# Weight folding made beside the first routing, combination and q, k, v projections in one stage, value products by single units

## The diff under test

Folding leaves `combine`. Its loads are issued at the end of SP's work in `project_out`; PE's 96 matmuls stand first in PE's work of `route_tokens`; the copies, rotations and high parts are ACT's there, ahead of the exponential, and the low parts POOL's; SP stores both to DRAM (1.5 MB and 0.5 MB) and waits for them at the end of that block. The joint stage loads them back.

`combine` and `project_qkv` become `combine_and_project`, a loop of 21 steps in which every engine does in step j the fetched tiles 2j and 2j+1 (adds), the turned pair i = j-2 and the unit m = j-5. Only three chunks of `x2_T` are kept. The norm is applied by ACT (scale and bias, the shift made by DVE), the low part of the rotated half is made by POOL, between its fetches; the values of two tiles are copied at once. `got` holds 12 tiles.

In attention an AV takes one unit (`GROUP = 1`), and three constants of the planner are changed.

```diff
+            fold["load"](sp)
+        @block.gpsimd
+        def _(pool):
+            fold["zeros"](pool)
...
+        @block.sync
+        def _(sp):
+            fold["store"](sp)
+        @block.gpsimd
+        def _(pool):
+            fold["lows"](pool)
         @block.tensor
         def _(pe):
+            fold["tensor"](pe)
...
+            fold["scalar"](act)
...
+    def scalar(act):
+        act.wait_ge(folded, 1)
         for w in range(2):
             for c in range(DH):
+                act.activation(full[:, w, c, :].rearrange("p (r h d) -> p r h d", r=2, h=NH),
+                               k.psum[:, w, c * D:(c + 1) * D].rearrange("p (h r d) -> p r h d", h=NH, r=2), ACT.Copy)
+        act.activation(full[:, 2, :, :], k.psum[:, 2, :].rearrange("p (c n) -> p c n", c=DH), ACT.Copy).then_inc(copied, 1)
+        act.wait_ge(copied, 1)
+        act.activation(wfold[:, HIGH, :, :, :], full[:, :, :, :], ACT.Copy).then_inc(high, 1)
         for w in range(2):
             for c in range(DH):
                 src = full[:, w, c, P:].rearrange("p (i j) -> p i j", j=2)
                 dst = rot[:, w, c, :].rearrange("p (i j) -> p i j", j=2)
+                act.activation(dst[:, :, 0], src[:, :, 1], ACT.Copy, scale=-1.0)
+                last = act.activation(dst[:, :, 1], src[:, :, 0], ACT.Copy)
         last.then_inc(turned, 1)
         act.wait_ge(turned, 1)
+        act.activation(wrot[:, HIGH, :, :, :], rot[:, :, :, :], ACT.Copy).then_inc(high, 1)
+    def lows(pool):
+        pool.wait_ge(high, 1)
+        pool.tensor_tensor(wfold[:, LOW, :, :, :], full[:, :, :, :], wfold[:, HIGH, :, :, :].bitcast(F32), ALU.subtract).then_inc(low, 1)
+        pool.wait_ge(high, 2)
+        pool.tensor_tensor(wrot[:, LOW, :, :, :], rot[:, :, :, :], wrot[:, HIGH, :, :, :].bitcast(F32), ALU.subtract).then_inc(low, 1)
+    def store(sp):
+        sp.wait_ge(low, 1)
+        sp.dma_start(a["fold_parts"], wfold[:, :, :, :, :].rearrange("p s w h d -> p (s w h d)").bitcast(F32)).then_inc(k.fold_saved, 16)
+        sp.wait_ge(low, 2)
+        sp.dma_start(a["rot_parts"], wrot[:, :, :, :, :].rearrange("p s w h d -> p (s w h d)").bitcast(F32)).then_inc(k.fold_saved, 16)
+        sp.wait_ge(k.fold_saved, 32)
...
+def combine_and_project(nc, k, a):
+    R = 12
+    XR = 3
+    TURN, QKV = 2, 5
...
+            sp.wait_ge(k.fold_saved, 32)
+            sp.dma_start(k.wfold[:, :, :, :, :].rearrange("p s w h d -> p (s w h d)").bitcast(F32), a["fold_parts"]).then_inc(fold_in, 16)
+            sp.dma_start(k.wrot[:, :, :, :, :].rearrange("p s w h d -> p (s w h d)").bitcast(F32), a["rot_parts"]).then_inc(fold_in, 16)
...
+            def low_rot(m):
+                pool.wait_ge(high[ROT], m + 1)
+                pool.tensor_tensor(parts[:, ROT, m % 2, LOW, :], rest[:, m % 2, :], parts[:, ROT, m % 2, HIGH, :].bitcast(F32),
+                                   ALU.subtract).then_inc(low[ROT], 1)
+            pool.wait_ge(k.take_ready, 1)
+            for n in range(R):
+                gather(n)
+            pool.memset(k.v[:, :, :, HD:HD + 1], 1.0).then_inc(v_ones, 1)
+            for j in range(NU + QKV):
+                if j > QKV:
+                    low_rot(j - QKV - 1)
+                for n in (2 * j + R, 2 * j + R + 1):
+                    if n < NT:
+                        gather(n)
+            low_rot(NU - 1)
...
+            for j in range(TURN, NU + QKV):
+                i, m = j - TURN, j - QKV
+                if m == 0:
+                    pe.wait_ge(fold_in, 32)
+                if m >= 0:
+                    plain(m)
+                    rotated(m)
+                if i < NPAIR:
+                    turn(i)
+                if m >= 0:
+                    values(m)
...
+            def apply(g):
+                act.wait_ge(shifted, g + 1)
+                for n in range(g * LNG, (g + 1) * LNG):
+                    last = act.activation(k.stream[:, n, :], k.stream[:, n, :], ACT.Identity, bias=shift[:, n:n + 1], scale=k.rstd[:, n:n + 1])
+                last.then_inc(k.ln_sems[4], 1)
...
+            for j in range(NU + QKV):
+                i, m, g = j - TURN, j - QKV, j // 2 - 1
+                if j % 2 == 0 and 0 <= g < NG_LN:
+                    norm.root(act, g)
+                if m >= 1:
+                    high_part(m - 1, ROT)
+                if j % 2 == 0 and 0 <= g < NG_LN:
+                    apply(g)
+                if m >= 0:
+                    high_part(m, PLAIN)
+                if 0 <= i < NPAIR:
+                    turn(i)
+                if m >= 0:
+                    v_copy(m)
+            high_part(NU - 1, ROT)
...
+            def rope(m):
+                c = m // 2
+                if m % 2 == 0:
+                    dve.wait_ge(t_in[c % 2], 16 * 2 * (c // 2 + 1))
+                dve.wait_ge(projected[ROT], m + 1)
+                if m >= 2:
...
+            def invert(g):
+                _, _, root, inv, _ = k.ln_sems
+                tiles = slice(g * LNG, (g + 1) * LNG)
+                dve.wait_ge(root, NT // LNG * norm.turn + g + 1)
+                dve.reciprocal(k.rstd[:, tiles], k.rstd[:, tiles]).then_inc(inv, 1)
+                dve.wait_ge(inv, NT // LNG * norm.turn + g + 1)
+                dve.scalar_tensor_tensor(shift[:, tiles], k.moments[:, tiles, 0], -1.0, k.rstd[:, tiles], ALU.mult, ALU.mult).then_inc(shifted, 1)
...
+            for j in range(NU + QKV):
+                i, m, g = j - TURN, j - QKV, j // 2 - 1
+                if j % 2 == 0 and 0 <= g < NG_LN:
+                    invert(g)
+                if 2 * j < NT:
+                    for c in range(K_MOE):
+                        add(2 * j, c)
+                        add(2 * j + 1, c)
+                if m >= 0:
+                    low_part(m)
+                    rope(m)
+                if 0 <= i < NPAIR:
+                    turn(i)
+                if j % 2 and 2 * j < NT:
+                    dve.wait_ge(added, 2 * j + 2)
+                    norm.stats(dve, j // 2)
...
+GROUP = 1
...
-    SEEN, SOON = 80, 200
-    LATENCY, LANDED, CLOSE, REACT = 270, 6000, 900, 2500
+    SEEN, SOON = 80, 100
+    LATENCY, LANDED, CLOSE, REACT = 270, 6000, 900, 1000
...
-        if 4 * av + 3 < st and (4 * av + 3) in exped:
-            n, qc, kt = units[2 * av]
+        last_exp = 2 * GROUP * (av + 1) - 1
+        if last_exp < st and last_exp in exped:
+            n, qc, kt = units[GROUP * av]
             if kt or not any(w[1] == "OCOPY" for w in to_act):
-                ready = max(exped[4 * av + 3], o_copied if kt == 0 else 0) + SEEN
-                can.append((max(pe, ready, max(half)), pe + REACT - 100 * (st // 2 - 2 * av - 2), "AV", av))
+                ready = max(exped[last_exp], o_copied if kt == 0 else 0) + SEEN
+                can.append((max(pe, ready, max(half)), pe + REACT - 300 * (st // 2 - GROUP * av - 2), "AV", av))
...
-                pe.wait_ge(taken, slots["ST", 4 * g + 3] + 1)
-                for u in (2 * g, 2 * g + 1):
+                pe.wait_ge(taken, slots["ST", 2 * GROUP * (g + 1) - 1] + 1)
+                for u in range(GROUP * g, GROUP * (g + 1)):
...
-                        act.wait_ge(av_done, (u - RING_P) // 2 + 1)
+                        act.wait_ge(av_done, (u - RING_P) // GROUP + 1)
...
+        with ExitStack() as routing:
+            a["fold_parts"] = nc.dram_tensor("fold_parts", [P, 2 * 3 * DH * D], F32).ap()
+            a["rot_parts"] = nc.dram_tensor("rot_parts", [P, 2 * 2 * DH * P], F32).ap()
+            fold = fold_weights(k, a, routing)
+            project_out(nc, k, a, fold)
+            make_indices(nc, k)
+            route_tokens(nc, k, a, fold)
```

More of the change, by code:

```diff
@@ L1141, in project_qkv @@
         parts = sb("qk_split", [P, 2, 2, 2, CH], F32R)
+        fetched = [sem(f"fetched{r}") for r in range(R)]
+        first, added, turned, x_high, x_low = (sem("combine_" + n) for n in ("first", "added", "turned", "high", "low"))
         t_in = [sem(f"rope_in{b}") for b in (0, 1)]
@@ new lines, in turn, with plain @@
+            def turn(i):
+                norm.wait(pe, i // 2)
+                if i >= 1:
+                    pe.wait_ge(x_low, i)
+                for h in range(DH):
+                    for j in range(2):
+                        at = (h * 2 + j) * P
+                        last = pe.transpose(ps[:, 7, at:at + P], k.stream[:, 2 * i + j, h * P:(h + 1) * P], k.ident[:, :])
+                last.then_inc(turned, 1)
+            def plain(m):
+                c, w = m // 2, m % 2
+                pe.wait_ge(x_low, 2 * c + 2)
+                if m >= 2:
+                    pe.wait_ge(low[PLAIN], m - 1)
+                project(ps[:, bank(m, PLAIN), :], k.wfold, 0, w, slice(c % XR * CH, (c % XR + 1) * CH)).then_inc(projected[PLAIN], 1)
@@ L1235, in _, with turn @@
+            for j in range(TURN, NU + QKV):
[9 more added lines that the diff above has]
+                    values(m)
         @block.scalar
         def _(act):
+            def turn(i):
```

(6 more changed lines are left out.)

256 lines of the change are left out of this document (83 added, 173 removed).

## The computation

```
# end of layer 0: each token takes the rows of its two experts
y = gates[:, 0] * out[idx[:, 0], loc[:, 0]] + gates[:, 1] * out[idx[:, 1], loc[:, 1]]
x2 = layernorm(x1 + y)
# q, k, v of layer 1: down to 64 latent channels per head, up to 16
q = (x2 @ Wq_down) per head @ [Wq_up_c | Wq_up_e]; the e half is rotated by cos, sin; k alike
v = (x2 @ Wv_down) per head @ Wv_up
p = softmax(causal(q k^T / 4));  o = p v
```

## Where the time went without the edit

| | |
|---|---|
| median of 3 runs | 3937.84 us (3933.68 to 3948.41) |
| the profiled execution's own time | 3930.04 us |
| its span, first to last instruction | 3928.6 us |
| mean granted TensorE clock | 0.913 |
| busy: PE, DVE, ACT, POOL | 84%, 75%, 51%, 29% of the span |

### Profiler output for the unedited kernel

One profiled execution on the slowest core, in us unless ns is written; L12 is line 12 of the kernel. 1 busy time (PEld: TensorE's weight loads), 2 busy tenths in 40 slices (PEclk: granted clock), 3 DMA queues, 4 the chain that ended last, 5 costly groups with the idle time before them and its releaser, 6 DMA issues. The chain is left out here.

```text
span 3928.6 us, 70266 instructions
## 1 busy us (share of the span) xinstructions
PE 3287.0 (84%) x25130; PEld 2351.6 (60%) x25130; DVE 2937.5 (75%) x5125; ACT 1988.5 (51%) x4068; POOL 1134.7 (29%) x1385
## 2 busy tenths in 40 slices
PE   3676777760999938799999999999999955999997
PEld 1676777730888837444555555555555434888886
DVE  7999999750444456688888888888889315888888
ACT  3444444310555412266777777777777832333333
POOL 6888888506122160000111111202111130000000
PEclk7888888875999958688999999999999977999999
DMA  3000000013222145510302122120300000000001
GB/s 136 1 1 0 0 0 0 0 46 125 75 85 85 54 120 186 96 17 7 45 19 42 28 33 37 24 41 18 45 13 13 11 21 9 13 12 12 12 12 43
DMA packets 85210, 150.94 MB, mean 38 GB/s; under 512 B 16624, under 2 KB 53381, under 8 KB 83250
## 3 DMA queue, kind: packets, MB, share of 16 engines
q1 hardware_dynamic: 64626, 104.12, 11.1%
q0 software_dynamic: 19584, 42.14, 3.5%
q10 hardware_dynamic: 768, 1.57, 0.3%
HBM read 90.60 MB, written 57.41 MB: 38 GB/s over the span
## 5 line engine op out<-in xcount | busy, mean ns | idle before, releaser
L1715 DVE TENSOR_REDUCE row_max<-psum 128x2 f32<-128x1024 f32 (+2 forms) x1152 | 1250.7, 1132 | 219.4 <-PE psum L1589 164.8
L1668 ACT ACTIVATE probs_T<-psum 128x512 f32<-128x512 f32 (+3 forms) x2304 | 1120.9, 566 | 366.8 <-PE psum L1613 284.5
L1613 PE MATMUL psum<-q_rows,k_rows 50*128 50x512 f32 (+3 forms) x2304 | 771.8, 440 | 14.2 <-ACT probs_T L1668 10.9
L370 PE MATMUL psum<-h_hist,stream 128*128 128x192 f32 x2816 | 501.4, 344 | 230.2 <-ACT h_hist L351 230.2
L1589 PE MATMUL psum<-k_rows,q_rows 48*128 48x512 f32 (+3 forms) x2304 | 641.9, 452 | 39.4 <-DVE row_max L1715 24.1
L325 POOL TENSOR_TENSOR x_times_b<-x_slab,B_sb 128x384 f32<-128x384 f32 (+1 forms) x828 | 623.7, 818 | 80.0 <-DVE psum L276 73.8
L370 PEld LDWEIGHTS psum<-h_hist,stream 128*128 128x128 f32 x2816 | 495.0, 203 | 237.2 <-ACT h_hist L351 154.7
L1633 PE MATMUL psum<-probs_T,v_all 128*17 128x256 f32 (+1 forms) x8704 | 600.6, 378 | 1.6 <-issue 1.6
L1613 PEld LDWEIGHTS psum<-q_rows,k_rows 50*128 50x128 f32 x2304 | 365.7, 188 | 325.0 <-ACT probs_T L1668 275.3
L351 ACT ACTIVATE h_hist<-psum 128x384 f32<-128x384 f32 (+1 forms) x828 | 339.4, 453 | 359.3 <-DVE psum L276 359.3
L1963 PE MATMUL psum<-x_T,w_part 128*128 128x512 f32 x1632 | 404.2, 397 | 25.4 <-POOL w_part L2023 25.4
(11 more groups left out here) (212 smaller groups left out, 3252.3 us busy)
## 6 DMA issues: line engine op xcount, KB each, us to landing
w_raw<-in_w SPq DMA_DIRECT2D x16, 1024.0 KB, 8.2
qk_rows<-qk_split SPq DMA_DIRECT2D x64, 256.0 KB, 3.4
q_rows<-qk_rows SPq DMA_DIRECT2D x42, 256.0 KB, 12.1
k_rows<-qk_rows SPq DMA_DIRECT2D x42, 256.0 KB, 17.5
inbox<-zeros SPq DMA_DIRECT2D x8, 1024.0 KB, 10.3
xe_sb<-inbox SPq DMA_DIRECT2D x8, 1024.0 KB, 6.0
outbox<-ye_sb POOLq DMA_DIRECT2D x8, 1024.0 KB, 10.3
o_raw<-o_acc POOLq DMA_DIRECT2D x64, 128.0 KB, 2.0
```

Of the source, the lines that this page charges most:

```text
L370: last = pe.matmul(ps[:, 1 + j, 0:BL * DH * CHUNKS], diag[:, s, :], hist[:, j, :, :, :].rearrange("p t h (s c) -> p (t h) s c", s=NS)[:, : ...
L1613: last = pe.matmul(ps[:, bank, o:CH], kk[at, b, kt * P:(kt + 1) * P], q[at, b, qc * CH + o:(qc + 1) * CH], start=True, stop=not diag)
L1668: act.activation(pt[:, u % RING_P, j, o:CH], ps[:, S_BANKS + at_item % RING_ST, o:CH], ACT.Exp, scale=SCALE).then_inc(taken, 1)
L1715: dve.tensor_reduce(mx[:, n % 4, heads[0]:heads[-1] + 1, QT * c + i % QT, mm], ps[:, banks, 0:width], AX.X, ALU.max).then_inc(maxed, 1)
```

## Forecast, written ahead of the run

Bounds: no full engine in `combine`, PE in `project_qkv`, POOL's fetches, PE with ST waits in attention, DVE's chain in routing. Terms 17 - 50 - 25 = -58 from 3930 give 3872, plus 8 for the median: 3880 us; range 3825 to 3945.

## Timing with the edit

Run time went down by 1.2%.

The changed kernel takes 3893.0 us (median of 4 runs, 3888.2 to 3902.0) for 3935.8 before: ratio 0.988, 95% interval [0.9851, 0.991]. On another chip, timed again beside some of the experiments, it was 3905.1 for 3939.4: 0.9917 [0.9897, 0.9937]. Forecast were 3880 and a range of 3825 to 3945. The profiled execution took 3888.8 us, span 3887.2, for 3930 before.

The account below looks back on a forecast made before the run.

Parts of the forecast that it names:

- Routing, +17: First routing: folding moved there delays the counting products and DVE's chain, so the block ends later: +17 us, bounds +6 to +25.
- The rival with folding at full clock: First routing: the folding runs at full clock and the stage loses about 6 us: 3869 us; chance 0.08.
- Joint stage, -50: The merged `combine` and `project_qkv`: DVE sets the pace at 7.5 us a step, attention starts earlier: -50 us, bounds -62 to -38.
- POOL needs 4 x 1.37 + 1.15 = 6.6 us a step and is ahead by 12 tiles: Joint stage: POOL's fetches and low part take 6.6 us a step, hidden under DVE's 7.5.
- 0.9 us of blocking: Joint stage: POOL's low part of the rotated half holds up DVE's adds with two SBUF inputs, 0.9 us a step.
- Attention, -25: Attention: one unit per AV costs more changes but gives back waits: net -25 us, +60 to -75 held likely.
- The cycle forecast at 1.21 us: Attention: a cycle of one AV unit and two pairs of score matmuls takes 1.21 us, 2.43 for two units.
- The number of changes: Attention: 576 more changes between AV and scores, 0.30 us for two units, costing 173 us in all.
- what came back: Attention: of the ST waits for ACT to free a bank, 275 us, some 200 us are given back.
- Rival 1: Attention: the added changes outweigh the returned waits; with half returned attention loses 73 us, kernel 3978 us; chance 0.13.
- 2 (single units back to back as before): Attention: the planner puts two single AVs back to back wherever it did before, so no gain there: 3905 us; chance 0.12.
- 4 (more locking or late fetches in the joint stage, 3892): Joint stage: DVE and POOL lock each other out more, or fetches are delayed, 8.7 us a step: 3892 us; chance 0.12.

Follow-up runs that it names:

- experiment 8: The changed kernel with 32 of the 96 folding products ahead of the two counting products on PE and 64 behind: 3914.4 us, 0.9926.
- experiment 9: The changed kernel with fetches 6 tiles ahead, rotated low part on DVE, folded high parts stored first, folding products in the stage before routing: 3869.0 us, 0.9834.

## Afterwards

### Why the prediction was right or wrong

The direction, the range and two of the three terms held, one of these two in its net alone; the total was 13 us too low (17 against the profiled execution).

1. **Routing, +17: right** (+16.8). Each step stands where it was put: 96 products at the lower clock, 3.5 us of DVE beside POOL's low part, the end by the landing of the stores (SP's wait and experiment 8 show it is those, and not DVE, though in the changed kernel the two are 0.4 us apart). The rival with folding at full clock fell: mean 392 ns a product. The Trainium skill's rule (TensorE: Matmul & The Clock Gate, section "What's actually happening") that sustained matmuls release the throttle does not hold here: 20 us of them stayed at 1.2 GHz, and in experiment 9 the clock even fell under them.
2. **Joint stage, -50: the term that was mis-sized** (-28.3). The step that failed is "POOL needs 4 x 1.37 + 1.15 = 6.6 us a step and is ahead by 12 tiles; ... All three are hidden under DVE". I compared rates, and took the lead in tiles as a reserve. For the fetches it is one; for the low part queued behind them it is a debt: 48 fetches, 63 us, before POOL's first low part, while DVE needs that at its third rotation, 49.5 us after the first fetch. With the lead halved the stage took 152.8 us for the 149 of the forecast, and its steps 7.4 us for 7.5, so the rest of that sum stands. "0.9 us of blocking" a step was small too: the low part on DVE costs 0.69 us a unit, and still the stage got 9.5 us shorter (0.6 a unit), so with POOL's low part each unit lost 1.3. Only about 0.4 of that is seen as longer DVE operations.
3. **Attention, -25: right in the net and in the mechanism, with two terms too large.** The stretch gave 32.1 us, and at equal clock some 13 more (its opening had 97 us at the lower clock for 68 before). The cycle forecast at 1.21 us measured 1.22, the one before 2.59 and 2.60, and the price of a change 0.30 and 0.31. The number of changes was mis-sized: 412 more groups of value products and not 576, since the planner still puts single units back to back. So the changes cost about 128 us, not 173, and what came back is about 128 + 45 = 173 us, not 200 (estimates from these figures). That the net came close owes something to two errors of opposite sign. The forecast also took the regular cycle for granted, and it depends on the order: with the old constants the single units have that cycle as well, and still lose by more groups and by the cycles of 1.82 us. The constants had to move with the size of the group, and I gave them half a sentence in a rival. Rival 1, slower since too little is returned, is what single units with the old constants do (attention +50).
4. **Experts, 0 forecast, +4.7 measured.** From its first transfer to the first fetch this stretch took 503.7 to 508.4 us in thirteen profiles, and with the old routing alone 503.8, 508.2 and 507.6: scatter, no effect of the change.
5. **The rivals**: 2 (single units back to back as before) happens at 88 places of the middle 1000 us, but the attention gained all the same. 4 (more locking or late fetches in the joint stage, 3892) gave about the measured time, but mainly by another mechanism: with the lead halved 16.8 of the missing 22 us come back, so the larger part was the order on POOL's queue.

### What to carry to other kernels

When work moves onto a queue that runs ahead, count what is queued before its first instruction and compare that time with the consumer's first need, not the rates. Tune a planner's constants together with the grain of what it plans: here either edit alone made the attention 50 to 82 us longer, both together 32 shorter. And before shortening a chain, see which parallel chain ends the stage, for it may be the other.

### What was not expected of the hardware

- TensorE's clock fell to 1.2 GHz at 869 to 875 us in all thirteen profiles, also in experiment 9, where PE went on without a gap: the fall stayed at its time when the work around it had changed.
- A wait of PE's weight loads for ACT on record need not cost anything: in the changed kernel 82 cycles of attention with such a wait took 1.220 us, the 140 without 1.223.
- The same attention code had 89 to 168 us of low clock in its opening between profiles. A gain of 26 us in the stage before vanished in one such profile and stood in another. Single profiles can't judge a change of this size.
- A DVE add of 128x256 with two SBUF inputs took 1.5 us instead of 0.48 beside a POOL operation of 1.3 us with two of them: one that began with POOL's at 1509.1 ended 0.2 us after it.
